# A decoder layer on one Trainium2 core: the stacked self-attention operands built in DRAM instead of at the read, and the first weight piece split ahead of row 0

## What was changed

The parts are written to DRAM in the layout of the stacks: three writes for the keys (high twice, low once) onto a block diagonal, and three for the queries. The zeros between the key blocks are written once, at the start, from a zeroed `q_stack`, and the writes of row 0 wait for that transfer. The stacks are then read with one transfer for the keys and one for each half of the queries. Per row that is 6 writes and 3 reads for 4 writes and 12 reads; the key read carries the zeros too. Before row 0, ScalarE and VectorE split the first weight piece before they take the transposed row, and the fillers go from 7 and 10 to 2 and 9. The waits on counts follow the new number of transfers.

```diff
--- before.py
+++ after.py
@@ -34,14 +34,17 @@
 VW = 2 * SD
 VHALF = GH * VW + SD
 HALF_TOK = 4 * P
+PART = 2 * SD
+K_ROW = 8 * P
+K_PAIR = PART * K_ROW + 2 * P
 
 
 def decoder(nc, x, ctx, pos, mask, wq_s, wk_s, wv_s, wo_s, wq_x, wk_x, wv_x, wo_x,
             router_w, router_b, expert_b, c_ident, c_causal, c_rope_self, c_rope_cross, out):
     k_dram = nc.dram_tensor("k_cross", (NG, XD, NB * P), F32, kind="Internal").ap()
     v_dram = nc.dram_tensor("v_cross", (NB, P, NG * XD), F32, kind="Internal").ap()
-    q_split = nc.dram_tensor("q_split", (2, P, GH * P), F32, kind="Internal").ap()
-    k_split = nc.dram_tensor("k_split", (2, P, P), F32, kind="Internal").ap()
+    q_rows = nc.dram_tensor("q_rows", (3 * PART, NG // 2, GH * P), F32, kind="Internal").ap()
+    k_rows = nc.dram_tensor("k_rows", (6 * PART, 8 * P), F32, kind="Internal").ap()
 
     with ExitStack() as whole:
         def sem(name):
...
@@ -307,38 +309,38 @@
             load_row(2)
             for k in range(SELF_W, KEY_W):
                 load_weights(k)
+            k_stacked = bass.AP(k_rows.tensor, k_rows.offset, [[K_ROW, 3 * PART], [K_PAIR, NG // 2], [1, 2 * P]])
+
             def keys_out(r):
 
-                for part, (high_or_low, ready) in enumerate(((kT_h, kT_hs), (kT_l, kT_ls))):
+                for high_or_low, ready, parts in ((kT_h, kT_hs, (0, 1)), (kT_l, kT_ls, (2,))):
                     sp.wait_ge(ready, ONE + r + 1)
-                    sp.dma_start(k_split[part], as_read(high_or_low[:])).then_inc(k_out, 16)
+                    for part in parts:
+                        own_blocks = bass.AP(k_rows.tensor, k_rows.offset + part * PART * K_ROW,
+                                             [[K_PAIR // 2, NG], [K_ROW, SD], [1, P]])
+                        sp.dma_start(own_blocks, as_read(high_or_low[:])).then_inc(k_out, 16)
 
             def queries_out(r):
 
-                for part, (high_or_low, ready) in enumerate(((qT_h, qT_hs), (qT_l, qT_ls))):
+                for high_or_low, ready, parts in ((qT_h, qT_hs, (0, 2)), (qT_l, qT_ls, (1,))):
                     sp.wait_ge(ready, ONE + r + 1)
-                    sp.dma_start(q_split[part], as_read(high_or_low[:]).rearrange("p j t -> p (j t)")).then_inc(q_out, 16)
+                    for part in parts:
+                        sp.dma_start(q_rows[part * PART:(part + 1) * PART].rearrange("x c n -> c x n"),
+                                     as_read(high_or_low[:]).rearrange("p j t -> p (j t)")).then_inc(q_out, 16)
 
             def stack_keys(r):
 
-                sp.wait_ge(k_out, 32 * (r + 1))
+                sp.wait_ge(k_out, 48 * (r + 1))
                 sp.wait_ge(s_ready, ONE + max(r - 1, 0) * NU)
-                for part, of in enumerate(K_PARTS):
-                    for e in range(2):
-                        a = part * PART + e * SD
-                        sp.dma_start(as_read(k_stack[a:a + SD, r % 2, :, e * P:(e + 1) * P]),
-                                     k_split[of].rearrange("(c e d) t -> e d c t", e=2, d=SD)[e])\
-                            .then_inc(k_stack_in, 16)
+                sp.dma_start(as_read(k_stack[0:3 * PART, r % 2]), k_stacked).then_inc(k_stack_in, 16)
 
             def stack_queries(r, i):
 
-                sp.wait_ge(q_out, 32 * (r + 1))
+                sp.wait_ge(q_out, 48 * (r + 1))
                 if r:
                     sp.wait_ge(s_ready, ONE + (r - 1) * NU + 4 * i + 4)
-                for part, of in enumerate(Q_PARTS):
-                    sp.dma_start(as_read(q_stack[part * PART:(part + 1) * PART, :, 2 * i:2 * i + 2, :]),
-                                 q_split[of].rearrange("(c x) (j t) -> x c j t", x=PART, t=P)[:, :, 2 * i:2 * i + 2, :])\
-                        .then_inc(q_stack_in[i], 16)
+                sp.dma_start(as_read(q_stack[0:3 * PART, :, 2 * i:2 * i + 2, :]).rearrange("x c j t -> x c (j t)"),
+                             q_rows[:, :, i * 2 * P:(i + 1) * 2 * P]).then_inc(q_stack_in[i], 16)
 
             def load_output_weights():
 
@@ -376,11 +378,15 @@
 
             def stacks_read(r):
 
-                sp.wait_ge(k_stack_in, 96 * r)
-                sp.wait_ge(q_stack_in[0], 48 * r)
-                sp.wait_ge(q_stack_in[1], 48 * r)
-
+                sp.wait_ge(k_stack_in, 16 * r)
+                sp.wait_ge(q_stack_in[0], 16 * r)
+                sp.wait_ge(q_stack_in[1], 16 * r)
+
+            sp.wait_ge(stack_zero, 1)
+            sp.dma_start(k_stacked, as_read(q_stack[0:3 * PART, 0:2]).rearrange("x c j t -> x (c j t)")\
+                         .rearrange("x (c t) -> x c t", c=NG // 2)).then_inc(k_zeroed, 16)
             sp.wait_ge(stack_zero, 2)
+            sp.wait_ge(k_zeroed, 16)
             keys_out(0)
             queries_out(0)
             stack_keys(0)
...
@@ -724,8 +730,9 @@
             act.wait_ge(eps_set, 1)
             load_table(ACT.Sqrt)
             spread_of(0, 1, 1)
+            split_high1(range(0, 1))
             take_xnT(0)
-            split_high1(range(0, 4))
+            split_high1(range(1, 4))
             take_v(0)
             take_kT(0)
             take_qT(0)
...
@@ -1056,8 +1063,9 @@
             nc.vector.tensor_tensor(posn[:], posi[:], posf[:], ALU.add).then_inc(pos_b, 1)
             dve.wait_ge(pos_b, 1)
             nc.vector.tensor_scalar(posu[:], posn[:], 0.0, float(MAXPOS - 1), ALU.max, ALU.min).then_inc(pos_ready, 1)
+            split_low1(range(0, 1))
             low_xnT(0)
-            split_low1(range(0, 3))
+            split_low1(range(1, 3))
             first_statistics(range(1, 2))
             dve.wait_ge(small_in, 32)
             rotate_q(0)
...
@@ -1476,9 +1484,9 @@
                     nc.tensor.matmul(bank[3][:, 0:P], ident[:], ident[:], start=True, stop=True)
 
             pe.wait_ge(ident_in, 16)
-            keep_busy(7)
+            keep_busy(2)
             turn_x(0)
-            keep_busy(10)
+            keep_busy(9)
             wait_for_split(pe, 1)
             make_q(0, range(0, 2))
             wait_for_split(pe, 2)
```

More of the change, by code:

```diff
@@ L199, in decoder @@
                                                                      "kT_ls"))
-        stack_zero, k_out, q_out = sem("stack_zero"), sem("k_out"), sem("q_out")
+        stack_zero, k_zeroed, k_out, q_out = sem("stack_zero"), sem("k_zeroed"), sem("k_out"), sem("q_out")
         k_stack_in, q_stack_in = sem("k_stack_in"), [sem("q_stack_in0"), sem("q_stack_in1")]
@@ L238, in decoder @@
         TABLE_ROWS = {5: (0, 2), 6: (2, 4), 7: (4, 6)}
-        Q_PARTS, K_PARTS, PART = (0, 1, 0), (0, 0, 1), 2 * SD
         SLOTS = NB * NU
@@ L658, in take_kT @@
                 act.wait_ge(kT_ps, ONE + r + 1)
-                act.wait_ge(k_out, 32 * r)
+                act.wait_ge(k_out, 48 * r)
                 nc.scalar.copy(kT_h[:], bank[6][:, 0:P]).then_inc(kT_hs, 1)
@@ L663, in take_qT @@
                 act.wait_ge(qT_ps, ONE + r + 1)
-                act.wait_ge(q_out, 32 * r)
+                act.wait_ge(q_out, 48 * r)
                 nc.scalar.copy(qT_h[:], bank[7][:].rearrange("p (j t) -> p j t", j=GH)).then_inc(qT_hs, 1)
@@ L988, in low_kT @@
                 dve.wait_ge(kT_hs, ONE + r + 1)
-                dve.wait_ge(k_out, 32 * r)
+                dve.wait_ge(k_out, 48 * r)
                 low(kT_l[:], bank[6][:, 0:P], kT_h[:]).then_inc(kT_ls, 1)
@@ L1399, in scores @@
                     pe.wait_ge(stack_zero, 2)
-                    pe.wait_ge(k_stack_in, 96 * (r + 1))
-                    pe.wait_ge(q_stack_in[0], 48 * (r + 1))
+                    pe.wait_ge(k_stack_in, 16 * (r + 1))
+                    pe.wait_ge(q_stack_in[0], 16 * (r + 1))
                 if u == 4:
-                    pe.wait_ge(q_stack_in[1], 48 * (r + 1))
+                    pe.wait_ge(q_stack_in[1], 16 * (r + 1))
                 for b in range(2):
```

## What the kernel has to compute

```python
x = x + self_attn(layernorm(x))      # acts here
x = x + cross_attn(layernorm(x), ctx, ctx, pos, mask)
x = x + routed(layernorm(x))

# self_attn
q, k, v = x @ Wq, x @ Wk, x @ Wv     # 32 heads of 16, 8 of 16, 8 of 16
q, k = rope(q), rope(k)
scores = q @ repeat(k, 4).T / sqrt(16)
out = (softmax(where(causal, scores, -inf)) @ repeat(v, 4)) @ Wo
```

## Where the time went without the edit

| | us |
|---|---|
| median of 3 runs | 815.79 |
| lowest, highest | 815.52, 816.49 |
| profiled execution, its own time | 813.68 |
| span of the profiled execution | 811.8 |
| TensorE busy | 765.1 (94%) |
| VectorE busy | 554.5 (68%) |
| ScalarE busy | 433.8 (53%) |
| GpSimd busy | 379.9 (47%) |

### Its profile

One profiled execution on the slowest core, in us unless ns is written; L12 is line 12 of the kernel. 1 busy time (PEld: TensorE's weight loads), 2 busy tenths in 40 slices (PEclk: granted clock), 3 DMA queues, 4 the chain that ended last, 5 costly groups with the idle time before them and its releaser, 6 DMA issues.

```text
span 811.8 us, 14855 instructions
## 1 busy us (share of the span) xinstructions
PE 765.1 (94%) x4440; PEld 627.5 (77%) x4440; DVE 554.5 (68%) x1995; ACT 433.8 (53%) x1456; POOL 379.9 (47%) x431
## 2 busy tenths in 40 slices
PE   6779899999998888999999999999999999999887
PEld 5667777777776756888888888888888888888773
DVE  5757556655654667776676676677677776777787
ACT  3776767767766843354444444444443543444642
POOL 4563454454554427554554454455455455544200
PEclk9999999999999999999999999999999999999999
DMA  7883322432431141312112112112012112100002
GB/s 246 243 195 118 119 82 80 133 94 81 129 98 62 52 130 41 103 33 86 40 40 79 40 40 82 37 39 92 27 40 92 31 35 92 40 1 15 1 1 104
DMA packets 64703, 62.75 MB, mean 77 GB/s; under 512 B 4689, under 2 KB 50913, under 8 KB 64625
## 3 DMA queue, kind: packets, MB, share of 16 engines
q1 hardware_dynamic: 64144, 60.67, 24.7%
q0 software_dynamic: 480, 1.14, 0.5%
HBM read 46.06 MB, written 15.73 MB: 76 GB/s over the span
## 4 chain that ended last, share of the span: by engine, by line
PE 74%; DVE 8%; ACT 7%; DMA 4%; issue 3%; SPq 2%; POOL 1%; ACTq 0%; DVEq 0%
PE bank L1315 10%; PE bank L1317 9%; PE bank L1316 9%; PE bank L1644 7%; PE bank L1648 7%; PE bank L1645 7%; PE bank L1584 7%; PE bank L1323 5%; ACT exps L621 4%; PE bank L1429 3%; PE bank L1677 2%; PE bank L1675 2%; PE bank L1674 2%; SPq L329 1%; DMA q_stack<-q_split 1%
## 5 line engine op out<-in xcount | busy, mean ns | idle before, releaser
L488 POOL TENSOR_TENSOR probs<-exps,rsums 128x256 f32<-128x256 f32 x256 | 161.9, 646 | 154.5 <-DVE rsums L926 149.5
L621 ACT ACTIVATE exps<-neg_scores,neg_max 128x128 f32<-128x128 f32 x512 | 199.3, 393 | 26.8 <-DVE neg_max L918 25.7
L839 ACT CAST pT_h<-bank 128x512 fp32r<-128x512 f32 x64 | 37.4, 584 | 136.9 <-PE bank L1323 136.9
L1315 PE MATMUL bank<-xn2T_l,wq_h 128*128 128x512 f32 x256 | 105.4, 412 | 1.5 <-DVE X L998 0.8
L1644 PE MATMUL bank<-wo_l,oT_h 128*128 128x512 f32 x256 | 100.4, 392 | 0.3 <-issue 0.3
L1317 PE MATMUL bank<-xn2T_h,wq_l 128*128 128x512 f32 x256 | 100.1, 391 | 0.0
L1316 PE MATMUL bank<-xn2T_h,wq_h 128*128 128x512 f32 x256 | 99.8, 390 | 0.0
L1645 PE MATMUL bank<-wo_h,oT_h 128*128 128x512 f32 x256 | 99.7, 389 | 0.0
L843 ACT CAST oT_h<-bank 128x512 fp32r<-128x512 f32 x64 | 37.7, 589 | 114.6 <-PE bank L1677 114.6
L621 ACT ACTIVATION_READ_ACCUMULATOR exps<-neg_scores,neg_max 128x1 f32 x512 | 97.4, 190 | 0.0
L554 POOL TENSOR_TENSOR Q<-ra,rb 128x512 f32<-128x512 f32 x64 | 83.8, 1310 | 17.8 <-DVE rb L1130 17.8
(11 more groups left out here) (171 smaller groups left out, 1675.4 us busy)
## 6 DMA issues: line engine op xcount, KB each, us to landing
ring<-in_L_xattn_Wq SPq DMA_DIRECT2D x32, 256.0 KB, 2.8
ring<-in_L_xattn_Wo SPq DMA_DIRECT2D x32, 256.0 KB, 2.6
q_stack<-q_split SPq DMA_DIRECT2D x48, 128.0 KB, 2.7
k_cross<-kxT SPq DMA_DIRECT2D x8, 512.0 KB, 3.2
v_cross<-vx SPq DMA_DIRECT2D x8, 512.0 KB, 2.9
k_g<-k_cross SPq DMA_DIRECT2D x8, 512.0 KB, 4.0
v_in<-v_cross SPq DMA_DIRECT2D x8, 512.0 KB, 5.5
X<-in_x SPq DMA_DIRECT2D x8, 256.0 KB, 6.9
```

The costliest lines, as they stand in the source:

```text
L488: nc.gpsimd.tensor_tensor(probs[:, i, h], exps[:, i, h], rsums[:, i, h].unsqueeze(2).to_broadcast([P, UH // 2, P]), ALU.mult)\
L621: last = nc.scalar.activation(exps[:, i, h, :], neg_scores[:, i, h, :], ACT.Exp, bias=neg_max[:, i, h:h + 1], scale=-1.0, accum_out=sums[: ...
L1315: nc.tensor.matmul(ps, a_h, b_l, start=(first and t == 0), stop=False)
```

## Timing with the edit

Run time went up by 7.9%.

| | before | after |
|---|---|---|
| median, us | 815.65 (812.89 to 816.49, 4 runs) | 878.59 (876.98 to 882.1, 4 runs) |
| span of the profiled execution | 811.8 | 874.4 |
| TensorE busy | 765.1 | 780.0 |
| granted clock, mean | 0.991 | 0.953 |

The ratio is 1.0785 (95% interval 1.0748 to 1.0822): the change costs some 63 us where 3.4 us of gain were forecast.

What follows compares the result with a forecast made beforehand. Row 0 was taken as bound by a chain through the engines and stack transfers, with TensorE nearly full afterwards; 2.4 us at the first scores plus 1.0 in rows 1 to 7 made 3.4, 815.8 to 812.4 us, range 810.4 to 814.8.

Steps and rivals of the forecast that it cites:

- The first weight piece split early: Head, projections: splitting in ScalarE's idle time starts the first product near 11.0 instead of 12.93; 1.9 us off.
- The stacks of row 0: Head: one key read for six saves some 3.3 us of issue, two writes give 0.8 back; first scores near 27.2.
- the 19 that I had put: Row 0: the writes also wait for the zeros, queued behind weight loads that take 9.7 us to land; near 19 us.
- The 2.4 us: Row 0: first scores about 2.4 us earlier than 29.67, the projections' 1.9 included.
- Rows 1 to 7: Later rows: 1.7 us of TensorE's waits for query reads should mostly go; counted as 1.0 because of added traffic.
- Fewer issues precede the query read: Rows 1 to 7: the reason given for most of the 1.7 us of query-read waits going.
- The way to slower: Zeros several us late delay row 0, extra bytes lengthen per-row waits: about 818 us; chance of slower 0.08.

Runs made afterwards that it cites:

- the head alone: Kernel of before with the first weight piece split ahead of row 0 and 2 and 9 fillers for 7 and 10, all transfers as before: 814.53 us, ratio 0.9986.

## Review

### Why the prediction was wrong

The main cause: the new query writes went out over four DMA engines instead of all 16, so that 768 KB a row took 10.5 us to land, counted from the last issue, where 512 KB had taken 2.3, and TensorE waited for the stack in every row. Its waits there rose from 2.9 to 59.0 us, and behind each wait it ran at half clock, with 14.9 us more of busy time. The write's destination loops over four head pairs, then 32 rows each, then 2 KB. The trace counts four completions for each such write and 16 for each write of the kernel before. With the same bytes sent to the same addresses in transfers of 32 rows, the last write landed in 1.7 us and the kernel took 843.45 us; with only an outermost loop of four forced upon the kernel of before, by a gap in DRAM behind each head pair, it took 857.05 us, at a DMA share of 0.24; with a gap behind every row instead, 128 steps, it took 815.24 us, no change that can be told from zero. The Trainium skill, DMA: Bandwidth & Descriptors, section "Why a DMA increments its semaphore by 16 and not by 1", states the rule: the slowest loop that isn't of size one is taken on both sides, and the transfer uses as many engines as the largest number up to 16 that divides both sizes. By that rule this write, with four steps in DRAM, gets four of 16, and the trace agrees with shares of 0.24 to 0.27.

**The first weight piece split early, forecast to take 1.9 us off.** The mechanism was right at its place: the first product began 2.2 us sooner. That this gain reaches the end was not borne out: with only the early split and the fewer fillers the kernel took 814.53 us for 815.47 (ratio 0.9986, 0.9963 to 1.0008), and its lead had shrunk from 2.6 to 0.55 us by 60 us into the span. What took the lead stays open.

**The stacks of row 0, first scores forecast near 27.2 us by one key read in place of six.** The saving in issue was real (1.07 us for 3.99), and the zeros landed at 18.6 us, near the 19 that I had put. The scores came at 36.65 us. The step that failed is the silent one: the landing of the query writes, for which the query read waits, has no term in the sum, here or in the later rows. I counted transfers and bytes and didn't look at how each write is laid out. The forecast fails without the new query transfers too: with only the keys' new layout and the head the scores came at 29.50 us, for 27.03 with the head alone, since the query writes went out later and took 4.35 us to land. (The 2.4 us were also less than the terms given for them: 1.9 + 3.3 - 0.8 is 4.4, and the 2.0 between were put down to the zeros without a sum.)

**Rows 1 to 7, forecast to gain 1.0 us from shorter waits.** This is where most of the loss lies: wait upon wait grew instead of going. "Fewer issues precede the query read" was true and idle, for the query read waits for the landing of the writes. Without the new query transfers, but with the keys' new layout and the head kept, the kernel took 816.49 us (ratio 1.0015, 0.9997 to 1.0032), so the rest of the change was worth nothing either. In that kernel's trace the single key read of 384 KB runs beside the query writes, which took 4.4 us to land for 2.3; that the one slows the other is read from the trace and was not tested.

**The way to slower, forecast at 818 us.** It named late zeros and extra bytes. The zeros held the first key write to 18.64 us, though the keys' high part was ready at 17.45, so they cost about 1 us at row 0; and with the same bytes spread over all engines the writes were quick. Neither was the main cause. The size was short by 60 us because the later rows have little slack before the scores: a delay of 8 us in landing came back as a wait of 6.6 to 8.4 us in each of rows 2 to 7, of 10.4 at row 0 and of 2.6 at row 1.

### What to carry to other kernels

Read a transfer's loops as well as its bytes: one whose outermost loop has few steps can leave most DMA engines idle (with four steps the trace had 4.1 packets under way, for 13.3 in the contiguous write), and the sign in a trace is a flat DMA share at a simple fraction (here 0.24 to 0.27 with four steps) beside a long landing. When a layout is moved from the read to the write, the awkward order moves with it; ask for both sides what the outermost loop is. And fewer issues are worth only what the chain waits for: here the landing of the writes ended last.

### What the runs showed of the hardware that was not expected

- The completions that ended a write followed its outermost loop: four for four steps, eight for eight, 16 for 32 or 128. Packets of 2 KB took 84 ns with about four under way and 85 ns with about 13.
- A write in four blocks of 32 rows ran at 77 to 86 GB/s with a gap of 512 bytes between blocks, and at 102 GB/s with rows 8 KB apart (what sets these two apart was not tested); a write with a gap after each of 128 rows ran at 232 GB/s, close to the 253 of the contiguous one.
- Behind each of the eight waits for the query stack, of 2.55 to 10.44 us, the granted clock was 0.50 (1.2 GHz) for at least 3 us, so that a wait can cost more than its length: 56.1 us more of waiting for the query stack went with 14.9 us more of busy time.
